# A graph network's last loop: one addition of 2048 numbers per group in place of two of 1024

### What is the reference?

```python
h = jnp.maximum(_layernorm(x, axis=-1), 0.0)
edge_input = jnp.concatenate([h[row], h[col], edge_attr], axis=-1)
messages = jax.nn.relu(edge_input @ W_weight + b_weight)
gates = jax.nn.sigmoid(edge_input @ W_gate + b_gate)
messages = messages * gates
h_new = jax.ops.segment_sum(messages, row, num_segments=h.shape[0])
x = x + h_new
```

### What was edited?

The two additions of a group become one of 8 x 256 numbers per partition, the two sigmoids become one, and the products are dealt to the banks in the order of the rows (`4 + 2 * a + u // 2`), so that products, `rows`, `pre`, `sig` and `msg` all keep one order. `z2_up`, `pre_up` and `acts` now rise once for each group; the products of a group wait once, for the whole addition of the group before, and the addition waits for all products of its group.

```diff
-                        sp.wait_ge(pre_up, 2 * (U * (w * GU + i) + s + 1))
+                        sp.wait_ge(pre_up, U * (w * GU + i) + s + 1)
...
                 for u in range(J // 2):
-                    if u % 2 == 0:
-                        pe.wait_ge(pre_up, 2 * (U - 1) + 2 * q + u // 2 + 1)
+                    if u == 0:
+                        pe.wait_ge(pre_up, U + q)
                     for a in range(2):
-                        mmi = pe.matmul(ps[:, 4 + u // 2 * 2 + a, (u % 2) * 2 * F:(u % 2 + 1) * 2 * F],
+                        mmi = pe.matmul(ps[:, 4 + 2 * a + u // 2, (u % 2) * 2 * F:(u % 2 + 1) * 2 * F],
                                         to_edge[a * H:(a + 1) * H, s % 2, u * P:(u + 1) * P],
                                         nodes_w[a * H:(a + 1) * H, s, :], start=True, stop=True)
-                        if u % 2 == 1:
-                            mmi.then_inc(z2_up, 1)
+                mmi.then_inc(z2_up, 1)
...
-                        at = (u // 2 * 4 + 2 * a + u % 2) * F
+                        at = (4 * a + u) * F
...
-                act.wait_ge(z2_up, 4 * q + 4)
+                act.wait_ge(z2_up, q + 1)
...
             def gate(s, q):
-                for h in range(2):
-                    act.wait_ge(pre_up, 2 * U + 2 * q + h + 1)
-                    nc.scalar.activation(sig[:, s % 2, 4 * h:4 * h + 4, :], pre[:, s % 2, 4 * h:4 * h + 4, F:2 * F],
-                                         ACT.Sigmoid).then_inc(acts, 1)
+                act.wait_ge(pre_up, U + q + 1)
+                nc.scalar.activation(sig[:, s % 2], pre[:, s % 2, :, F:2 * F], ACT.Sigmoid).then_inc(acts, 1)
...
-            dve.sem_inc(pre_up, 2 * U)
-            dve.sem_inc(z2_up, 8)
+            dve.sem_inc(pre_up, U)
+            dve.sem_inc(z2_up, 2)
...
-            def add_rows(s, q, h):
-                dve.wait_ge(z2_up, 4 * q + 2 * h + 10)
+            def add_rows(s, q):
+                dve.wait_ge(z2_up, q + 3)
                 nc.vector.tensor_tensor(
-                    pre[:, s % 2, 4 * h:4 * h + 4, :].rearrange("p (a j) f -> p a j f", a=2),
-                    ps[:, 4 + 2 * h:6 + 2 * h, :].rearrange("p a (j f) -> p a j f", j=2),
-                    rows[:, s].rearrange("p (a h j) f -> p a h j f", a=2, h=2)[:, :, h, :, 0:2 * F], ALU.add).then_inc(pre_up, 1)
+                    pre[:, s % 2], ps[:, 4:8, :].rearrange("p b (j f) -> p (b j) f", j=2),
+                    rows[:, s, :, 0:2 * F], ALU.add).then_inc(pre_up, 1)
...
             def gated(s, q):
-                dve.wait_ge(acts, 2 * q + 2)
+                dve.wait_ge(acts, q + 1)
```

More of the change, by code:

```diff
@@ L1485, in by_src_step @@
                     dve.wait_ge(m_up, q)
-                    for h in range(2):
-                        add_rows((s - 1) % U, q - 1, h)
+                    add_rows((s - 1) % U, q - 1)
                 if s > 1 or not first:
@@ L1500, in _ @@
                 dve.wait_ge(m_up, q)
-                for h in range(2):
-                    add_rows(U - 1, q - 1, h)
+                add_rows(U - 1, q - 1)
                 gated(U - 2, q - 2)
```

### Where does the old version spend its time?

How to read it: one execution, slowest core, us unless ns; L and a number is a source line. 1 busy time by engine, 2 the same in 40 slices (tenths; PEclk the granted TensorE clock), 3 DMA queues, 4 the chain that set the end, 5 groups by cost and what they waited for, 6 DMA issues and landing times.

```text
span 5483.9 us, 126786 instructions
## 1 busy us (share of the span) xinstructions
PE 4097.9 (75%) x37070; PEld 3493.6 (64%) x37279; DVE 3253.1 (59%) x7161; ACT 1791.0 (33%) x3919; POOL 3658.2 (67%) x3903
## 2 busy tenths in 40 slices
PE   4776666666666666699888888888888867999992
PEld 3366565565565566468777777777777765666662
DVE  6998777777777777742222222222222227999996
ACT  4022222222222222343322322232232224666662
POOL 3677777777777777357777777777777774444441
PEclk8898888888888888899999999999999998999996
DMA  5233322323223232565555555555555558999998
GB/s 174 59 81 80 78 75 75 78 75 78 75 75 78 75 78 76 161 212 174 165 168 165 164 168 165 164 164 168 165 164 167 166 155 275 311 314 313 311 310 312
DMA packets 457890, 865.45 MB, mean 158 GB/s; under 512 B 122763, under 2 KB 276053, under 8 KB 457695
## 3 DMA queue, kind: packets, MB, share of 16 engines
q1 hardware_dynamic: 215311, 438.16, 26.4%
q0 software_dynamic: 177312, 379.95, 23.7%
q10 hardware_dynamic: 65232, 46.95, 2.6%
HBM read 558.07 MB, written 313.00 MB: 159 GB/s over the span
## 4 chain that ended last, share of the span: by engine, by line
POOL 47%; issue 20%; DVE 11%; DMA 10%; PE 7%; ACT 2%; POOLq 2%; ACTq 1%; DVEq 0%; SPq 0%
POOL parts L582 19%; POOL gat L564 14%; POOL rows L564 14%; DMA parts<-rows,sidx 7%; DVE gat L1470 5%; DVE msg L1478 3%; ACT rows L994 2%; PE ps L661 2%; PE ps L692 1%; PE ps L862 1%; DVE to_node L1463 1%; PE ps L812 1%; PE ps L814 1%; PE ps L839 1%; POOLq L582 1%
## 5 line engine op out<-in xcount | busy, mean ns | idle before, releaser
L582 POOL DMA_INDIRECT parts<-rows,sidx x1664 | 1639.9, 986 | 520.6 <-issue 459.4
L736 PE MATMUL ps<-msg,to_node 128*128 128x128 f32 x3328 | 605.0, 357 | 696.6 <-DVE msg L1363 696.6
L812 PE MATMUL ps<-w_edge,gat 128*128 128x256 f32 x3328 | 1020.6, 389 | 1.9 <-DMA nodes_w<-table_b 1.9
L736 PEld LDWEIGHTS ps<-msg,to_node 128*128 128x128 f32 x3328 | 559.1, 262 | 718.4 <-issue 718.4
L814 PE MATMUL ps<-nodes_w,to_edge 128*128 128x256 f32 x3328 | 1008.3, 385 | 0.0
L564 POOL DMA_INDIRECT gat<-table,sidx x832 | 797.0, 958 | 271.2 <-issue 270.2
L564 POOL DMA_INDIRECT rows<-table,sidx x832 | 795.0, 956 | 253.5 <-issue 252.6
L1451 DVE COPY rows<-srcf 128x8 f32 x208 | 42.3, 203 | 1519.6 <-DMA parts<-rows,sidx 1519.5
L994 ACT ACTIVATE rows<-ps 128x512 f32<-128x512 f32 x832 | 434.5, 603 | 1481.7 <-DMA parts<-rows,sidx 1397.1
L814 PEld LDWEIGHTS ps<-nodes_w,to_edge 128*128 128x128 f32 x3328 | 644.1, 194 | 91.1
L812 PEld LDWEIGHTS ps<-w_edge,gat 128*128 128x128 f32 x3328 | 628.2, 194 | 82.5 <-issue 2.1
(11 more groups left out here) (221 smaller groups left out, 6706.1 us busy)
## 6 DMA issues: line engine op xcount, KB each, us to landing
rows<-parts SPq DMA_DIRECT2D x208, 1028.0 KB, 7.4
ea<-in_edge_attr SPq DMA_DIRECT2D x422, 256.0 KB
nodes_w<-table_b SPq DMA_DIRECT2D x208, 128.0 KB
parts<-rows,sidx POOLq DMA_INDIRECT x1664
nodes_w<-table_a SPq DMA_DIRECT2D x416, 64.0 KB, 5.1
gat<-table,sidx POOLq DMA_INDIRECT x832
rows<-table,sidx POOLq DMA_INDIRECT x832
x1w<-x ACTq DMA_DIRECT2D x208, 64.0 KB
```

The source lines that it names most:

```text
L582: nc.gpsimd.indirect_dma_start(out=parts, out_offset=bass.IndirectOffsetOnAxis(ap=sidx[:, s, j:j + 1], axis=0), in_=rows[:, s, j, :], in_o ...
L736: mmi = pe.matmul(out_ps, to_node[:, s % 2, j * P:(j + 1) * P], msg[:, s % 2, j * F:(j + 1) * F], start=(j == 0), stop=(j == J - 1))
L812: pe.matmul(z, eat[:, s % 2, j // 4, (j % 4) * P:(j % 4 + 1) * P], w_edge[:], start=True, stop=False)
```

### What were the times without the change?

| What | Before |
|---|---|
| Median of 3 runs (lowest to highest) | 5483.57 us (5478.14 to 5487.38) |
| Profiled execution: its own time / span | 5485.52 us / 5483.9 us |
| VectorE busy, 4960 to 5160 us | 200.00 of 200.00 us |
| TensorE busy there, granted clock | 180.62 us, 1.00 |
| ScalarE busy there | 127.11 us |
| GpSimd busy there | 83.69 us |
| DMA share there, rate | 1.02, 311 GB/s |

### What was predicted before the run?

VectorE was taken to set 4.00 us a group; after the change addition 2.27, handover 0.05, products 2.00, handover back 0.1 make 4.42 to 4.47 us, so 208 x 0.45 = 93 us more: 5576 us, range 5545 to 5603.

### Faster or slower?

Run time went up by 1.6%.

| What | Before | After |
|---|---|---|
| Median (lowest to highest), 8 runs each | 5483.51 us (5478.14 to 5487.38) | 5567.34 us (5565.69 to 5569.30) |
| Ratio, 95% interval | | 1.0155 (1.0143 to 1.0166) |
| Profiled execution: its own time / span | 5485.52 / 5483.9 us | 5566.21 / 5564.6 us |

A forecast was written before the change was run, and what follows sets the result against it.

The forecast's parts named there:

- What set the loop before: In the last loop before the change, VectorE sets the 4.00 us of each group, with no idle time between its operations.
- The main cause: In the last loop, one buffer of four banks makes addition and products strictly alternate, 4.42 to 4.47 us a group.
- What was to fit under the addition: In the last loop, the turning of the comparison (0.66 us), the eviction and the sums run during the merged addition.
- The condition for the loss: Between two additions, VectorE's gated product and comparison, 1.73 us, are shorter than the 2.00 us of the products.
- What the merge saves: In VectorE's additions, one start of an operation: one addition of 2272 ns, up to 0.07 us below the pair's 2.34.
- The size: Over 208 groups of the last loop, 0.45 us more each, 93 us in all.
- the handover to TensorE: In the last loop, from VectorE's addition to TensorE's products of the next group, about 0.05 us.
- the handover back: In the last loop, from the end of TensorE's products to VectorE's next addition, estimated at 0.1 us.
- the allowance on top of the sum: In the period of the last loop, the range above 4.42 us, up to 4.47 us; 0.45 us was taken as loss.
- The other side: In the last loop, products' handover hides better, VectorE stays the limit and gains 0.07 us a group: 5469 us; faster, chance 0.05.

### Why was the prediction right on the direction and 9 us too high?

**What set the loop before: right.** The prediction said that VectorE, with 4.00 us of work for each group, is the limit. TensorE was busy for 180.62 us of 200 too, and the DMA share stood at 1.02. With half of the products left out of the kernel before, its time stayed (5490.09 us, against 5489.58 us for the kernel before on the chip of that run). With the same left out of the changed kernel the group fell to 3.935 us and the DMA engines went to 318 GB/s, above their 311 GB/s before. So neither of the two was the limit, and VectorE was.

**The main cause: right, and isolated.** The prediction said that the merged addition turns the loop into a strict alternation of addition and products. In the changed kernel's steady loop the chain of waits holds nothing but 2.30 us of addition, 0.04 us, 2.02 us of products and 0.02 us, 4.39 us a group in place of 4.00, and 208 x 0.392 = 81.5 us of the 83.8 us are there. What was to fit under the addition does: TensorE's turning of the comparison and its sums are over at 5006.69 us, the addition at 5007.42 us. In the kernel before with nothing changed but its waits (products behind both additions, first addition behind all products), the loss is there without the merge: 4.48 us a group and 99 us, a ratio of 1.0184. Each of these two waits alone costs nothing: ratios of 1.0000 and 0.9999, both within 0.1%. As long as one side hands over in halves, the half that is ready hides the handover. One operation over all four banks can neither start on a half nor release one, and so it brings both waits at once.

**The condition for the loss: right, with a gap read 0.08 us too long.** The prediction compared VectorE's other work between two additions (1.13 + 0.60 = 1.73 us) with the products (2.00 us), and the products were longer. The 1.73 us run from the start of the gated product, but the products wait for the end of the addition, 0.07 to 0.08 us later (5007.42 against 5007.34), which leaves 1.65 us. With half of the products left out, which then took 1.13 us, the same merged addition made the kernel faster, 5477.79 against 5489.58 us. The loss is not in the operation but in 2.00 + 0.10 us of products and handovers that no longer fit into 1.65 us: 0.45 us a group against the 3.94 us of the merged loop that never waits, 0.39 us against the 4.00 us of before. Between products of 1.13 and of 2.00 us no length was tried.

**What the merge saves: right, at the upper end of what was named.** The prediction gave 0 to 0.07 us a group. Measured with the products out of the way, it is 0.065 us (3.935 against 4.00 us); the kernel's time fell by 11.8 us, where 208 x 0.065 makes 13.5. An addition of 2048 numbers takes 2292 ns, where 2272 ns were worked out. The Trainium skill ("VectorE: DVE Perf Modes", section "The TRN2 errata — SBUF-src ops pay a fixed extra latency per instruction") states (N + 151)/0.96 ns for a 32-bit `tensor_tensor` addition, 2291 ns at N = 2048; the trace agrees with 2292 ns where the addition starts after a wait, while in the loop without waits its record takes 2.34 us. The fixed part of that rule is not what a merge saves, though: 151 cycles would be 157 ns, and the trace shows 0.065 us. Operations in a row start before the record of the one ahead has ended (a pair's record is 2.34 us, not 2 x 1.21). From start to start a comparison of 512 numbers takes 0.60 us, an operation of 1024 takes 1.13 us and the addition of 2048 takes 2.20 us, which leaves 0.06 to 0.07 us for each start, and one such start is what the merge saved.

**The size: 0.45 us a group forecast, 0.39 measured.** The step that missed is the sum of the period. Its parts were 2.27 us for the addition, 0.05 for the handover to TensorE, 2.00 for the products and an estimated 0.1 for the handover back, 4.42 us; then 0.45 was taken as the loss, the middle of 4.42 to 4.47. The trace has 2.29, 0.05, 2.00 and 0.05. The handover back was half of the estimate, 0.05 us or 10 us of the whole, and the allowance on top of the sum, which no row carried, was worth 6 us more; the addition, 0.02 us longer than worked out, gave 4 us back. Together they make 93 us out of what is 81.5 us in the steady loop. The remaining 2 to 3 us of the 83.8 us were not traced to a step.

**The other side.** The strongest way to a faster kernel was said to be VectorE staying the limit, at 5469 us. With full products it did not happen: VectorE waited 0.37 us for the products in each group. It is what happens with products of 1.13 us: the kernel took 11.8 us less than before, where 14.6 us were forecast for that case.

### What carries over to other kernels?

Before merging operations that hand buffers over in parts, write down the loop between the two engines: merged operation + handover + the other engine's work on the whole buffer + handover. If that exceeds the engine's present period, the merge loses the difference; here it was 4.39 against 4.00 us for a saving of 0.065 us. Ask it of both directions: one coarse handover can be free while two are not, so a ready half on one side is enough to keep the loop open, but an operation over the whole buffer makes both coarse. The Trainium skill ("PSUM — Partial Sum Buffer", section "PSUM bank collisions raise a hardware error") asks for semaphores by bank and quadrant, or more simply by bank, rather than by address. The kernel before handed its buffer over in pairs of banks. No run here tried unguarded access.

### What did the runs show of the hardware?

- A handover between TensorE and VectorE by a semaphore took 0.05 to 0.07 us from the end of one's record to the start of the other's, in either direction (changed kernel: 5005.08 to 5005.13 and 5007.42 to 5007.48; with both waits whole in the kernel before: 5004.93 to 5005.00). The ends of TensorE's records are modelled by the profile.
- The mean busy share of the DMA engines can stand at 1.02 without being a limit: with a group of 3.935 us (the changed kernel with half of its products) it was 1.03 at 318 GB/s, with one of 4.39 us (the changed kernel) 0.96 at 284 GB/s. In this loop the share followed the pace and did not set it.
- Back to back, one more start of a VectorE operation on 1024 32-bit numbers costs 0.065 us. The records suggest about twice that: 1210 ns for 1024 numbers and 2292 ns for 2048 leave an estimated 128 ns of fixed part, but in a row the records overlap by 0.07 to 0.14 us.
